# A new order for the last stage of a two-layer cross-attention kernel, and its second layer's key products at the start

## The chip, the cores and the metric

The kernel runs on one core of one Trainium2 chip. The metric is the time of one execution on the device, in microseconds (us). The core has a matrix engine (TensorE, PE in the profile), a vector engine (VectorE, DVE), a scalar engine (ScalarE, ACT), a general engine (GpSimd, POOL) and SyncE (SP), which here issues most DMA transfers. Each engine runs its own instructions in order and waits on semaphores for the others. TensorE reads from SBUF and writes into eight banks of PSUM.

## The reference

Two layers over x (4 batches of 1024 tokens, 256 columns) with a context of 77 rows per batch:

```python
# layer 0
x = x + tanh(g_xattn[0]) * attention(layernorm(x), ctx, ctx, mask)
x = x + tanh(g_ffn[0]) * (moe(n) + shared(n))          # n = layernorm(x); 8 experts, top 2, hidden 256
# layer 1: 16 query heads of 16 columns, one shared key and value head of 16 columns
q, k, v = n @ Wq + bq, ctx @ Wk + bk, ctx @ Wv + bv
x = x + tanh(g_xattn[1]) * (attention(q, k, v) @ Wo + bo)
x = x + tanh(g_ffn[1]) * (silu(n @ w_gate.T) * (n @ w_up.T)) @ w_down.T     # hidden 768, integer weights / 127
```

The kernel folds layer 1's attention into small per-batch tables that depend on the context and the weights alone: key-query products `kqT`, a bias `kbias`, and value-output products `vo`. Making these three is called the set-up below.

## The kernel before

**Stage 1** (to about 206 us) goes over eight groups of 512 tokens (`g`): layer 0's attention, the second layer norm, routing to experts, and the shared expert for part of the tokens. Rows go to the experts' places in DRAM by indirect DMA from GpSimd. Expert weights come in through three buffers `stage` (SyncE, L304) and are split into a high and a low part, on ScalarE (`expert_high`, L639) and VectorE. SyncE's queue in one step is: `store_late`, three weight loads, the x load of two steps on, `store_mid` of the step before; after the steps 0 and 1 a store of zeros into the spare expert rows (L291) stands once.

**Stage 2** (to about 395 us) runs 71 tiles of 128 rows through their experts. SyncE loads each tile and stores each result (`store_tile`, L381).

**The turn** (to about 467 us): the late half of the shared expert's tokens in three parts (`late_up`, `late_down`, v = 0 to 2), and the set-up (`keys`, `queries`, `outs` on TensorE, L1339 to L1357; copies on ScalarE). Its six inputs are loaded just ahead of the last `store_tile`. Meanwhile GpSimd gathers the expert results: `gather(b, c, tiles)`, L571, two indirect DMAs per 128 tokens, eight per chunk. It waits for all result stores.

**The last stage** (from about 472 us) goes over four batches `b` of two chunks `c` of 512 tokens (`u` = 2b + c). Per chunk TensorE makes six up products `up3` (gate into bank 0 or 2, up into bank 1 or 3; L1412, L1413) and the down products `down3` (L1432, L1433), 4 token tiles `j` by 6 hidden slices `k`, high and low part each, into banks 0 to 3. For each slice ScalarE makes the silu (`sl3`, L890), VectorE multiplies it with the up product (`hidden3`, L1881), ScalarE copies that as high part (`g3h`, L639), and the low part `g3l` is the difference: on VectorE (L1885) for the first three slices of a batch, on GpSimd (L589) for the other nine. There are two buffers `sl3`, so a silu waits for the low part two slices back. Beside this the next batch is made ready: `x2` (weighted sum of the gathered rows, VectorE L1804, in two halves of four instructions), `stats3` and `stats4` (layer-norm statistics, L1813, L1816), `rstd3` (GpSimd: a sum and a power), `shift3` (VectorE L1829), `norm3` and `norm4` (ScalarE), `t3` and `t4` (transposes), `scores3`, `score_max`, `softmax3`, `scaled_values`, `out3`, `residual3` (L1865), `n4_low` (L1876). `final` (L1894) reads the down products and so frees banks 0 to 3 for the next chunk.

The order on every engine is written out by hand in its loop over `b`; nothing reorders it. Before the change the first part of `down3` (slices 0 to 3, all tiles) waits for the sixth hidden product of its chunk:

```python
pe.wait_ge(sem("g3_done"), n + ML)
order = [(k, j) for k in range(ML - 2) for j in range(GT)]
```

Of the kernel before, what the change touches and what calls it, by code (L numbers as in the profile page):

```python
# [6 lines left out]
B, S, D, KV = 4, 1024, 256, 77  # L7
# [3 lines left out]
P = 128  # L11
# [26 lines left out]
def flamingo_kernel(nc, i, out):  # L38
    ctx = ExitStack()
    with ctx:  # L40
# [145 lines left out]
        wk = c1.put("wk", [P, KD, DH], F32)  # L186
        wv = c1.put("wv", [P, KD, P], F32)
        wqT = c1.put("wqT", [DH, D], F32)
        wo = c1.put("wo", [P, KD, D], F32)
        bqk = c1.put("bqk", [DH, 2], F32)  # L190
        bvr = c1.put("bvr", [P, 1], F32)
        kT = c1.put("kT", [DH, B, KV], F32)
        vT = c1.put("vT", [P, B, KV], F32)
        kqT = c1.put("kqT", [P, KD, B, KV], F32)
        kbias = c1.put("kbias", [KV, B], F32)
        vo = c1.put("vo", [97, B, D], F32)
        shift_sum = [cb.put(f"shift_sum{p}", [P, NG * 2 * GT], F32) for p in range(2)]
# [17 lines left out]
        sl3 = [a3.put(f"sl3{p}", [P, 512], F32) for p in range(2)]  # L215
# [27 lines left out]

        late_rows = nc.dram_tensor("late_rows", [NL, 2, P, KD * GT * P], F32, kind="Internal").ap()
# [32 lines left out]

        POOL_LOWS = ML - 3 + ML

        def low_of(n):  # L280

            b, m = n // (GB * ML), n % (GB * ML)
            return ("low_vector", 3 * b + m + 1) if m < 3 else ("low_pool", POOL_LOWS * b + m - 2)

# [4 lines left out]
        def _(sp):  # L289
# [46 lines left out]
            small(bs2f, i["bs2"].partition_broadcast(3))  # L336
            load_x(1, 1)
# [16 lines left out]
            sp.wait_ge(sem("filled"), 1)  # L354
            small(xs[SPARE:ROWS, :].rearrange("(a p) d -> p a d", p=P),
# [50 lines left out]

            sp.wait_ge(sem("y_mm_done"), NT)
            for dst, src in ((wk.rearrange("p k j -> p (k j)"), "wk"),
                             (wv.rearrange("p k j -> p (k j)"), "wv"), (wqT, "wqT"), (wo.rearrange("p k j -> p (k j)"), "wo"),
                             (bqk, "bqk"), (bvr, "bv")):  # L410
                small(dst, i[src], "l1_in")
            store_tile(NT - 1, (NT - 1) % 4)
            sp.wait_ge(sem("filled"), 3)
            for b in range(B):
                small(vo[96:97, b, :], i["bo"], "l1_in")
# [13 lines left out]
            load_late(1)  # L429
            load_a(1)  # L430
            load_late(2)
# [13 lines left out]
        def _(pool):  # L445
# [58 lines left out]
            rstd_of(0, 0, "n1_done")  # L504
            rstd_of(0, 1, "n1_done")
# [54 lines left out]
            pool.wait_ge(sem("y_mm_done"), NT)  # L560
            pool.wait_ge(sem("y_sum_done"), NT)
            pool.memset(vo[64:96, :, :], 0.0).then_inc(sem("filled"), 1)
# [24 lines left out]
            def low3(b, c, m):  # L587
                pool.wait_ge(sem("g3h_done"), (b * GB + c) * ML + m + 1)
                pool.tensor_tensor(g3l[:, m, :], sl3[m % 2], g3h[:, m, :], ALU.subtract).then_inc(sem("low_pool"), 1)  # L589

# [17 lines left out]
            rstd3(0, 2, "n3_done")  # L608
            for b in range(B):
# [4 lines left out]
                if nxt:  # L614
                    rstd3(0, u + 1, "n3_done")
                if more:
                    gather(b + 2, 0, range(2, GT))
                for m in range(3, ML):
                    low3(b, 0, m)
                if more:  # L620
                    gather(b + 2, 1, range(GT))
                low3(b, 1, 0)
                low3(b, 1, 1)
                if nxt:
                    rstd3(1, u, "n4_done")
                low3(b, 1, 2)
                low3(b, 1, 3)
                if nxt:
                    rstd3(1, u + 1, "n4_done")
                low3(b, 1, 4)  # L630
                low3(b, 1, 5)
                if more:
                    rstd3(0, u + GB, "n3_done")
# [3 lines left out]
        def _(act):  # L637
# [98 lines left out]

            def step(g, p, ffn=True, nxt=True):
# [10 lines left out]
                if nxt:  # L748
                    ln1_apply(g + 1, 1 - p, second)
                expert_high(g, 0)  # L750
# [14 lines left out]
                if ffn:  # L765
                    hidden_high(f, 3)
                expert_high(g, 1)
# [17 lines left out]
            softmax(0)  # L785
            step(0, 0, ffn=False)
# [94 lines left out]
            def hidden3(b, c, m, between=None):  # L881
# [3 lines left out]
                if n >= 2:  # L885
                    name, count = low_of(n - 2)
                    act.wait_ge(sem(name), count)
                else:
                    act.wait_ge(sem("hl_done"), MS * (NG + NL - 1) + MS - 1 + n)
                act.activation(sl3[m % 2], bank[:, 2 * (m % 2), :], ACT.Silu, scale=DEQ).then_inc(sem("sl3_done"), 1)  # L890
# [8 lines left out]
                copy(g3h[:, m, :], sl3[m % 2]).then_inc(sem("g3h_done"), 1)  # L899
# [15 lines left out]
            def keys_copy():  # L915
                act.wait_ge(sem("setup_mm"), 1)
                act.activation(kT.rearrange("j b s -> j (b s)"), bank[0:DH, 4, 0:B * KV], ACT.Identity, bias=bqk[:, 1:2])\
                    .then_inc(sem("setup_copied"), 1)
                act.activation(vT.rearrange("j b s -> j (b s)"), bank[:, 5, 0:B * KV], ACT.Identity, bias=bvr)\
                    .then_inc(sem("setup_copied"), 1)  # L920

            def setup_copy():
                act.wait_ge(sem("setup_mm"), 2)
                for m in range(KD):
                    copy(kqT[:, m, :, :].rearrange("p b s -> p (b s)"), bank[:, 6 + m, 0:B * KV])\
                        .then_inc(sem("setup_copied"), 1)
                copy(kbias, bank[0:KV, 6, 400:400 + B]).then_inc(sem("setup_copied"), 1)
                act.wait_ge(sem("setup_mm"), 3)
                act.wait_ge(sem("filled"), 3)
                for h in range(2):  # L930
                    copy(vo[0:KV, 2 * h:2 * h + 2, :].rearrange("p b d -> p (b d)"), bank[0:KV, 5 - h, :])\
                        .then_inc(sem("setup_copied"), 1)

# [6 lines left out]
            keys_copy()  # L940
            late_silu(0, 3)
            late_high(0, 3)
            setup_copy()
# [26 lines left out]
            for b in range(B):  # L970
# [8 lines left out]
                if b == 0:  # L979
                    copy_n4(1)  # L980
                elif nxt:
                    copy_n3(u)
                hidden3(b, 0, 3, nxt and (norm3, u + 1, first))
                if b == 0:
                    copy_n3(u)
# [17 lines left out]
        def _(pe):  # L1003
# [149 lines left out]

            def step(g, b, bn, p, ffn=True, nxt=True):
# [5 lines left out]
                if ffn:  # L1160
                    up(f, 1)
                else:
                    keep_warm(3)
# [14 lines left out]
                else:  # L1178
                    keep_warm(6)
# [15 lines left out]
            keep_warm(5)  # L1195
# [4 lines left out]
            pe.wait_ge(sem("bias_ready"), 2)  # L1200
            for g in range(1, NG):
# [16 lines left out]
            def tables():  # L1218
                pe.wait_ge(sem("ge_done"), 2)
                pe.wait_ge(sem("filled"), 2)  # L1220
# [114 lines left out]
            def keys():  # L1335
                pe.wait_ge(sem("l1_in"), 16 * 10)
                pe.wait_ge(sem("xTl_done"), NT)
# [748 lines left out]
```

## Time and profile before

| | us |
|---|---|
| median of 3 runs | 677.69 (677.11 to 680.73) |
| profiled execution | 678.5 |
| its span, first to last instruction | 676.7 |
| TensorE busy | 616.5 (91% of the span) |
| VectorE busy | 424.9 (63%) |
| ScalarE busy | 377.2 (56%) |
| GpSimd busy | 294.7 (44%) |

Busy shares are means over stages with different limits. TensorE's busy time counts matmuls from start to modelled end, and they overlap in its pipeline, so sums of single durations are longer than the time they take together. An idle stretch is put down to the instruction that released it. The profile also tells the clock that TensorE was granted: full speed is 2.4 GHz, the lower level 1.2 GHz.

### The profile page before, as it was taken

The page shows a single profiled execution, that of the slowest core. Times are in us where ns is not written, and L with a number is a line of the kernel's source. Part 1 is how long each engine was busy: PE and PEld are TensorE (multiplying, and loading weights), DVE is VectorE, ACT ScalarE, POOL GpSimd, SP SyncE. Part 2 cuts the span into 40 slices and gives each one's busy share as a digit, 9 for nine tenths or more (in the row PEclk, how much of TensorE's full clock was granted, in tenths as well). Part 3 has the DMA queues.
Part 4 walks back from the last instruction along what each step waited for, and adds up shares of the span by engine and source line. Part 5 has one row for each costly group of instructions (what it writes and reads, how often), then busy time and mean ns, then how long its engine had stood idle before and what let it go on. Part 6 is the DMA issues. An engine that isn't in the chain of part 4 may idle for free.

```text
span 676.7 us, 12755 instructions
## 1 busy us (share of the span) xinstructions
PE 616.5 (91%) x3602; PEld 507.0 (75%) x3602; DVE 424.9 (63%) x1255; ACT 377.2 (56%) x836; POOL 294.7 (44%) x376
## 2 busy tenths in 40 slices
PE   6788889898998999999999999997897988989986
PEld 5476768786766888888888877876675766867875
DVE  3567677884765666666666644658648738836432
ACT  3577888786634555555555542553745544555532
POOL 4126366564361354322332347744464574225033
PEclk8889899898999999999999999999998999999899
DMA  5335445554086833333333249120130421000000
GB/s 151 122 109 187 150 156 187 195 172 140 25 288 215 277 105 106 104 105 108 103 108 104 73 161 339 57 69 20 43 95 0 133 79 40 32 0 32 32 31 32
DMA packets 57775, 75.85 MB, mean 112 GB/s; under 512 B 7201, under 2 KB 47340, under 8 KB 57452
## 3 DMA queue, kind: packets, MB, share of 16 engines
q1 hardware_dynamic: 50364, 55.89, 25.4%
q0 software_dynamic: 7344, 19.14, 8.7%
q8 instruction: 33, 0.54, 0.3%
q14 instruction: 34, 0.28, 0.1%
HBM read 43.68 MB, written 31.33 MB: 111 GB/s over the span
## 4 chain that ended last, share of the span: by engine, by line
PE 52%; DVE 14%; issue 9%; ACT 9%; POOL 8%; DMA 4%; SPq 3%; POOLq 0%; ACTq 0%; DVEq 0%
PE bank L1069 11%; PE bank L1071 10%; PE bank L1070 10%; DVE sl L1881 3%; PE bank L1432 3%; PE bank L1433 3%; PE bank L1252 2%; PE bank L1243 2%; POOL yr L571 2%; ACT sl L890 2%; PE bank L1412 2%; PE bank L1413 2%; DVE xa L1804 2%; PE bank L1375 2%; POOL rows_by_expert L490 1%
## 5 line engine op out<-in xcount | busy, mean ns | idle before, releaser
L527 POOL TENSOR_TENSOR yg<-yg,b 128x256 f32<-128x256 f32 x71 | 52.3, 737 | 115.5 <-ACT yg L639 115.4
L1412 PE MATMUL bank<-n4Th,wint 128*128 128x512 f32 x192 | 79.7, 415 | 10.7 <-DVE sl L1881 5.7
L1765 DVE TENSOR_TENSOR hb<-bank,b 128x512 f32<-128x512 f32 x71 | 49.1, 692 | 59.3 <-PE bank L1071 58.9
L490 POOL DMA_INDIRECT rows_by_expert<-n,pos x64 | 64.4, 1007 | 48.3 <-DVE pos L1649 31.9
L1413 PE MATMUL bank<-n4Tl,wint 128*128 128x512 f32 x192 | 77.5, 404 | 0.0
L589 POOL TENSOR_TENSOR g3l<-sl,g3h 128x512 fp32r<-128x512 f32 x36 | 46.5, 1292 | 64.1 <-ACT g3h L639 64.0
L639 ACT ACTIVATE hTh<-bank 128x256 fp32r<-128x256 f32 x71 | 27.3, 384 | 82.0 <-PE bank L1252 82.0
L571 POOL DMA_INDIRECT yr<-expert_out,out_row x64 | 63.0, 985 | 22.1 <-issue 18.1
L1432 PE MATMUL bank<-wint,g3h 128*128 128x256 f32 x192 | 50.6, 302 | 12.1 <-DVE sl L1881 12.1
L639 ACT ACTIVATE g3h<-sl 128x512 fp32r<-128x512 f32 x60 | 37.8, 629 | 42.2 <-DVE sl L1881 31.3
L1881 DVE TENSOR_TENSOR sl<-bank,sl 128x512 f32<-128x512 f32 x48 | 32.9, 685 | 37.9 <-ACT sl L890 37.7
L1069 PE MATMUL bank<-w13h,xTh 128*128 x142 | 56.4, 397 | 0.2 <-DVE xTl L1772 0.2
L1071 PE MATMUL bank<-w13h,xTl 128*128 x142 | 56.0, 394 | 0.0
L1070 PE MATMUL bank<-w13l,xTh 128*128 x142 | 55.7, 393 | 0.0
L1069 PE MATMUL bank<-n2Th,wsh 128*128 128x256 f32 (+1 forms) x128 | 44.3, 346 | 12.2 <-DVE x L1590 10.0
L1412 PEld LDWEIGHTS bank<-n4Th,wint 128*128 128x128 f32 x192 | 36.9, 192 | 22.9 <-DVE sl L1881 9.0
L1432 PEld LDWEIGHTS bank<-wint,g3h 128*128 128x128 f32 x192 | 38.2, 199 | 15.2 <-DVE sl L1881 14.4
L1433 PE MATMUL bank<-wint,g3l 128*128 128x256 f32 x192 | 48.3, 290 | 0.0
L1069 PE MATMUL bank<-w2h,hTh 128*128 x142 | 45.8, 323 | 0.3 <-DVE hTl L1769 0.3
L890 ACT ACTIVATE sl<-bank 128x512 f32<-128x512 f32 x48 | 28.3, 590 | 27.1 <-PE bank L1413 25.0
L1413 PEld LDWEIGHTS bank<-n4Tl,wint 128*128 128x128 f32 x192 | 37.1, 193 | 8.1
L1071 PE MATMUL bank<-n2Th,wsl 128*128 128x256 f32 (+1 forms) x128 | 41.7, 326 | 0.0
(259 smaller groups left out, 1806.0 us busy)
## 6 DMA issues: line engine op xcount, KB each, us to landing
xg<-rows_by_expert SPq DMA_DIRECT2D x71, 128.0 KB, 2.0
expert_out<-yg SPq DMA_DIRECT2D x71, 128.0 KB, 1.7
stage<-in_wexp SPq DMA_DIRECT2D x24, 256.0 KB, 3.6
xin<-in_x SPq DMA_DIRECT2D x8, 512.0 KB, 4.0
x_shared<-x SPq DMA_DIRECT2D x8, 512.0 KB, 3.2
xa<-x_shared SPq DMA_DIRECT2D x4, 1024.0 KB, 10.5
out<-ost SPq DMA_DIRECT2D x8, 512.0 KB, 2.9
wint<-in_wint POOLq DMA_DIRECT2D x3, 768.0 KB, 9.6
```

The source lines that it names most:

```text
L490: pool.indirect_dma_start(out=xs, out_offset=bass.IndirectOffsetOnAxis(ap=pos[p][:, k, j:j + 1], axis=0), in_=n2[p][:, j, :], in_offset=No ...
L527: pool.tensor_tensor(yg[s], yg[s], b2[:, bass.ds(e, 1), :].rearrange("p a d -> p (a d)"), ALU.add)\
L571: pool.indirect_dma_start(out=yr[:, c, k, j, :], out_offset=None, in_=ys, in_offset=bass.IndirectOffsetOnAxis(ap=out_row[:, b * GB + c, k, ...
L639: return act.activation(dst, src, ACT.Copy)
L1069: mm(o, ah, bh, start=first, stop=False)
L1070: mm(o, ah, bl, start=False, stop=False)
L1071: return mm(o, al, bh, start=False, stop=final)
L1412: mm(o, s, n4Th[c][:, k, :], start=(k == 0), stop=False)
L1413: last = mm(o, s, n4Tl[c][:, k, :], start=False, stop=(k == KD - 1))
L1432: mm(bank[:, j, 0:D], g3h[:, k, t], wdv[:, k, :], start=(k == 0), stop=False)
L1433: last = mm(bank[:, j, 0:D], g3l[:, k, t], wdv[:, k, :], start=False, stop=(k == ML - 1))
L1881: tt(sl3[m % 2], bank[:, 2 * (m % 2) + 1, :], sl3[m % 2], ALU.mult).then_inc(sem("g3_done"), 1)
```

## The change

It has three parts.

1. The set-up moves to the start. Its six inputs are loaded ahead of the second x load; `keys`, `queries` and `outs` replace the small products `keep_warm` around step 0, with their copies on ScalarE. The tables are stored to DRAM by SyncE after step 1 (it first loads the bias row and waits for it), since their place in SBUF later holds expert weights, and loaded back after stage 2.
2. At the turn the last result store no longer has loads ahead of it, and the loads of xa(1) and of the third late part wait until the gathers of chunk 0 and chunk 1 have landed.
3. In the last stage all low parts are made on VectorE, `sl3` has three buffers, the down products begin with token tiles 0 and 1 once the fifth hidden product is done, the gathers and `rstd3` of GpSimd stand without low parts between them, and `x2`, `stats3`, `shift3`, `residual3` and `t3` take other places.

The core of the diff:

```diff
@@ SyncE @@
             small(bs2f, i["bs2"].partition_broadcast(3))
+            for dst, src in ((wk..., "wk"), (wv..., "wv"), (wqT, "wqT"), (wo..., "wo"), (bqk, "bqk"), (bvr, "bv")):
+                small(dst, i[src], "l1_in")
             load_x(1, 1)
...
             step(1, 1)
             sp.wait_ge(sem("filled"), 1)
+            small(vo0[96:97, :, :], i["bo"].unsqueeze(1).broadcast_to([1, B, D]), "bo_in")
+            sp.wait_ge(sem("setup_copied"), 7)
+            sp.wait_ge(sem("bo_in"), 16)
+            small(kq_kept, kq0..., "l1_out")
+            small(kb_kept, kb0, "l1_out")
+            small(vo_kept, vo0..., "l1_out")
...
+            store_tile(NT - 1, (NT - 1) % 4)
             sp.wait_ge(sem("y_mm_done"), NT)
-            for dst, src in ((wk..., "wk"), ...): small(dst, i[src], "l1_in")
-            store_tile(NT - 1, (NT - 1) % 4)
+            sp.wait_ge(sem("l1_out"), 48)
+            small(kqT..., kq_kept, "l1_back")
...
             load_late(1)
+            sp.wait_ge(sem("gathered0"), 128)
             load_a(1)
+            sp.wait_ge(sem("gathered1"), 128)
             load_late(2)
@@ TensorE @@
             scores_back(0)
-            keep_warm(5)
+            keys()
...
-                    keep_warm(3)
+                    queries()
...
-                    keep_warm(6)
+                    outs()
...
-                    pe.wait_ge(sem("g3_done"), n + ML)
-                    order = [(k, j) for k in range(ML - 2) for j in range(GT)]
+                    pe.wait_ge(sem("g3_done"), n + ML - 1)
+                    order = [(k, j) for half in (range(0, 2), range(2, GT)) for k in range(ML - 2) for j in half]
...
+                    if (k, j) == (0, 2):
+                        pe.wait_ge(sem("g3_done"), n + ML)
...
-                if nxt and b:
+                if nxt:
                     t3(u)
-                up3(b, 0, 3)
-                if nxt and b == 0:
-                    t3(u)
-                for m in range(4, ML):
+                for m in range(3, ML):
                     up3(b, 0, m)
@@ ScalarE @@
             softmax(0)
+            keys_copy()
             step(0, 0, ffn=False)
...
-                if n >= 2:
-                    name, count = low_of(n - 2)
-                    act.wait_ge(sem(name), count)
+                if n >= 3:
+                    act.wait_ge(sem("low3_done"), n - 2)
@@ GpSimd @@
                 if more:
-                    gather(b + 2, 0, range(2))
...
-                for m in range(3, ML):
-                    low3(b, 0, m)
...
+                    gather(b + 2, 0, range(GT))
+                    gather(b + 2, 1, range(GT))
+                    rstd3(0, u + GB, "n3_done")
```

SyncE's queue after step 1 of stage 1 before: `stage` are the weights of the next step, `xin` an x load, `x_shared` the store of step 0's rows, `late_rows` the stores of the late tokens.

```order
L297 DMA xin_93<-in_x 128x4x256
L309 DMA x_shared<-x_101 128x4x256
L291 DMA rows_by_expert<-zeros 128x8x256
L317 DMA late_rows<-n2Th 256x1x256
L317 DMA late_rows<-n2Tl 256x1x256
L304 DMA stage_98<-in_wexp 128x512
```

The same place after the change:

```order
L297 DMA xin_93<-in_x 128x4x256
L309 DMA x_shared<-x_101 128x4x256
L291 DMA vo_189<-in_bo 1x4x256
L291 DMA kq_kept<-kq_187 128x616
L291 DMA kb_kept<-kb_188 77x4
L291 DMA vo_kept<-vo_189 97x1024
L291 DMA rows_by_expert<-zeros 128x8x256
L317 DMA late_rows<-n2Th 256x1x256
L317 DMA late_rows<-n2Tl 256x1x256
L304 DMA stage_98<-in_wexp 128x512
```

Four transfers now stand between the store of step 0's rows and the zeros; SyncE waits between the first and the second of them.

VectorE ahead of the last stage's first hidden products, before (`sl` is the hidden product, `n4Tl` is `n4_low`, `xa<-yr` is `x2`, `nb` is `shift3`):

```order
L1920 SCALAR_TENSOR_TENSOR xa_193<-bank,gains,xa_193 128x512
L1804 SCALAR_TENSOR_TENSOR xa_192<-yr,gate_all,xa_192 128x256 x4
L1876 TENSOR_TENSOR n4Tl_203<-bank,n4Th_201 128x512 x2
L1829 SCALAR_TENSOR_TENSOR nb_222<-mv_218,rs_224 128x4
L1881 TENSOR_TENSOR sl_205<-bank,sl_205 128x512
```

and after:

```order
L1918 SCALAR_TENSOR_TENSOR xa_196<-bank,gains,xa_196 128x512
L1825 SCALAR_TENSOR_TENSOR nb_226<-mv_222,rs_228 128x4
L1872 TENSOR_TENSOR n4Tl_206<-bank,n4Th_204 128x512 x2
L1800 SCALAR_TENSOR_TENSOR xa_195<-yr,gate_all,xa_195 128x256 x8
L1809 BN_STATS st_220<-xa_195 128x6 x4
L1812 BN_AGGR mv_222<-st_220 128x2 x4
L1878 TENSOR_TENSOR sl_208<-bank,sl_208 128x512
```

The shift moved ahead of the subtractions, and the whole weighted sum with its statistics now stands between them and the first hidden product.

VectorE at the end of batch 0, from the sixth hidden product of its second chunk, before (`ost` is `final`):

```order
L1881 TENSOR_TENSOR sl_206<-bank,sl_206 128x512
L1876 TENSOR_TENSOR n4Tl_203<-bank,n4Th_201 128x512 x2
L1813 BN_STATS st_216<-xa_193 128x6 x4
L1816 BN_AGGR mv_218<-st_216 128x2 x4
L1804 SCALAR_TENSOR_TENSOR xa_193<-yr,gate_all,xa_193 128x256 x4
L1894 SCALAR_TENSOR_TENSOR ost_195<-bank,fgain,xa_191 128x512 x2
```

and after:

```order
L1878 TENSOR_TENSOR sl_210<-bank,sl_210 128x512
L1872 TENSOR_TENSOR n4Tl_206<-bank,n4Th_204 128x512 x2
L1883 TENSOR_TENSOR g3l<-sl_210,g3h 128x512
L1800 SCALAR_TENSOR_TENSOR xa_196<-yr,gate_all,xa_196 128x256 x8
L1809 BN_STATS st_220<-xa_196 128x6 x4
L1812 BN_AGGR mv_222<-st_220 128x2 x4
L1892 SCALAR_TENSOR_TENSOR ost_198<-bank,fgain,xa_194 128x512 x2
```

A low part and four more instructions of the weighted sum came in ahead of `final`.

## Rows read from the trace of the kernel before

**Rows 1.** Chain that ended last, first 70 us: start, us, what.
```profile
24.50 1.53 PE bank L1055 x4
...
58.86 0.55 SPq L291
...
62.27 5.91 DMA stage<-in_wexp
```

**Rows 2.** The same chain at the turn, 395 to 430 us.
```profile
395.26 0.43 SPq L291
...
398.11 2.04 DMA expert_out<-yg
...
401.08 1.09 POOL yr L571
...
425.56 0.16 DVE nb L1829
...
429.76 0.50 PE bank L1069
```

**Rows 3.** The gathers of L571, from the view of that line.
```profile
DMA to landing us min/median/max: 2.7/2.8/7.0
```

**Rows 4.** Windows, one per batch: busy PE, PEld, DVE, ACT, POOL; clock, DMA, GB/s.
```profile
471.88:529.00 57.12, 49.59 (x257) 40.00 (x257) 36.28 (x88) 29.51 (x54) 32.14 (x33) 0.94 0.15 45
529.00:583.30 54.30, 47.58 (x250) 37.78 (x249) 36.22 (x90) 29.71 (x54) 30.73 (x32) 0.97 0.25 77
583.30:634.40 51.10, 47.25 (x252) 38.29 (x250) 28.61 (x70) 29.26 (x54) 15.28 (x15) 0.97 0.06 21
634.40:676.70 42.30, 34.83 (x194) 29.14 (x192) 14.51 (x22) 15.06 (x26) 11.58 (x9) 1.00 0.11 38
```

**Rows 5.** Waits of TensorE from 466 us: us in total, times, longest.
```profile
PE bank L1432 <- DVE sl L1881: 12.1, 8, 2.4
PE bank L1412 <- DVE sl L1881: 5.7, 6, 1.9
PE bank L1412 <- DVE n4Tl L1876: 3.9, 1, 3.9
PE bank L1367 <- DVE n4Tl L1876: 2.2, 1, 2.2
```

**Rows 6.** Windows, just after the first up product's wait.
```profile
472.00:476.00 4.00, 4.00 (x12) 3.10 (x13) 0.51 (x1) 1.14 (x3) 1.67 (x2) 0.60 0.31 98
```

**Rows 7.** Timeline of VectorE at the start: start, us, what, idle before.
```profile
12.79 1.40 DVE L1515 BATCH_NORM_STATS2 st<-xin 128x6 f32<-128x256 f32 x4 [6.76 <-DMA xin<-in_x]
...
20.04 0.47 DVE L1550 TENSOR_REDUCE negmax<-bank 128x4 f32<-128x308 f32 x1
```

**Rows 8.** TensorE's groups by line, 402 to 419 us: busy us, mean ns.
```profile
L1357 PE MATMUL bank<-wo,vT 128*77 128x256 f32 x16 | 3.7, 383 | 0.0
...
L1348 PE MATMUL bank<-kT,wqT 16*128 16x308 f32 x4 | 1.3, 444 | 0.0
```

**Rows 9.** Windows, one chunk's down products alone.
```profile
647.68:653.60 5.92, 5.92 (x49) 5.75 (x49) 0.75 (x1) 0.61 (x1) 1.38 (x2) 1.00 0.00 0
```

**Rows 10.** VectorE's groups by line from 466 us: busy us, mean ns, idle before.
```profile
L1804 DVE SCALAR_TENSOR_TENSOR xa<-yr,gate_all,xa 128x256 f32<-128x256 f32 x40 | 18.8, 530 | 0.0
L1813 DVE BATCH_NORM_STATS2 st<-xa 128x6 f32<-128x256 f32 x48 | 16.7, 410 | 0.0
L1894 DVE SCALAR_TENSOR_TENSOR ost<-bank,fgain,xa 128x512 f32<-128x512 f32 x16 | 11.6, 748 | 15.9 <-PE bank L1433 15.5
...
L1885 DVE TENSOR_TENSOR g3l<-sl,g3h 128x512 fp32r<-128x512 f32 x12 | 8.2, 683 | 0.0
...
L1829 DVE SCALAR_TENSOR_TENSOR nb<-mv,rs 128x4 f32<-128x4 f32 x13 | 7.5, 575 | 3.4 <-POOL rs L584 3.4
```

**Rows 11.** Timeline of GpSimd, gathers beside low parts on VectorE.
```profile
436.17 1.60 POOL L571 DMA_INDIRECT yr<-expert_out,out_row  x1 [0.20 <-issue]
...
446.84 0.94 POOL L571 DMA_INDIRECT yr<-expert_out,out_row  x1 [0.30 <-issue]
```

More of the change, by code:

```diff
@@ L214, in flamingo_kernel @@
         n4Tl = [a3.put(f"n4Tl{c}", [P, KD, GT * P], F32R) for c in range(GB)]
-        sl3 = [a3.put(f"sl3{p}", [P, 512], F32) for p in range(2)]
+        sl3 = [a3.put(f"sl3{p}", [P, 512], F32) for p in range(3)]
         g3h = a3.put("g3h", [P, ML, 512], F32R)
@@ L405, in _ @@
                 store_tile(t, t % 4)
+            store_tile(NT - 1, (NT - 1) % 4)
             sp.wait_ge(sem("y_mm_done"), NT)
[L408 to L411, printed above, removed]
-            store_tile(NT - 1, (NT - 1) % 4)
-            sp.wait_ge(sem("filled"), 3)
-            for b in range(B):
-                small(vo[96:97, b, :], i["bo"], "l1_in")
+            sp.wait_ge(sem("l1_out"), 48)
+            small(kqT.rearrange("p k b s -> p (k b s)"), kq_kept, "l1_back")
+            small(kbias, kb_kept, "l1_back")
+            small(vo.rearrange("p b d -> p (b d)"), vo_kept, "l1_back")
             def load_a(b):
@@ L504, in _ @@
             rstd_of(0, 0, "n1_done")
+            pool.wait_ge(sem("shift0"), 1)
+            pool.memset(vo0[64:96, :, :], 0.0).then_inc(sem("filled"), 1)
+            pool.wait_ge(sem("filled"), 1)
             rstd_of(0, 1, "n1_done")
@@ L735, in route_exp, with keys_copy, queries_copy, outs_copy @@
                 act.activation(elog, dlog, ACT.Exp).then_inc(sem("elog_done"), 1)
+            def keys_copy():
+                act.wait_ge(sem("setup_mm"), 1)
+                act.activation(kT.rearrange("j b s -> j (b s)"), bank[0:DH, 2, 0:B * KV], ACT.Identity, bias=bqk[:, 1:2])\
+                    .then_inc(sem("setup_copied"), 1)
+                act.activation(vT.rearrange("j b s -> j (b s)"), bank[:, 3, 0:B * KV], ACT.Identity, bias=bvr)\
+                    .then_inc(sem("setup_copied"), 1)
+            def queries_copy():
+                act.wait_ge(sem("setup_mm"), 2)
+                for m in range(KD):
+                    copy(kq0[:, m, :, :].rearrange("p b s -> p (b s)"), bank[:, m, 0:B * KV])\
+                        .then_inc(sem("setup_copied"), 1)
+                copy(kb0, bank[0:KV, 0, 400:400 + B]).then_inc(sem("setup_copied"), 1)
+            def outs_copy():
+                act.wait_ge(sem("setup_mm"), 3)
+                act.wait_ge(sem("filled"), 1)
+                for h in range(2):
+                    copy(vo0[0:KV, 2 * h:2 * h + 2, :].rearrange("p b d -> p (b d)"), bank[0:KV, 3 - h, :])\
+                        .then_inc(sem("setup_copied"), 1)
             def step(g, p, ffn=True, nxt=True):
@@ L766, in step @@
                     hidden_high(f, 3)
+                else:
+                    outs_copy()
                 expert_high(g, 1)
@@ L913, in late_high @@
                 copy(lhh[:, m, :], lsil[m % 2]).then_inc(sem("hh_done"), 1)
[L915 to L932, printed above, removed]
             late_silu(0, 0)
@@ L1991, in _ @@
                 hidden3(b, 0, 3)
-                low3(b, 2)
+                low3(b, 0, 2)
+                if more:
+                    x2(u + GB, (0,))
                 hidden3(b, 0, 4)
+                low3(b, 0, 3)
+                if more:
+                    x2(u + GB, (1,))
                 hidden3(b, 0, 5)
+                low3(b, 0, 4)
+                low3(b, 0, 5)
+                if more:
+                    stats3(u + GB)
                 if nxt:
```

169 lines of the change are left out of this document (81 added, 88 removed).

## The prediction, made before the changed kernel had run

> **What bounds the kernel now.** I read the chain of waits first, then the windows by batch, then TensorE's waits in the last stage. The chain shows three stretches where TensorE is not the bound, and the change touches all three.
>
> At the start a slow chain runs through all engines, and at 58 us SyncE's queue is on it: the 1 MB store of zeros and two more stores go out ahead of step 2's weights, whose first load is issued at 62.27 and lands 5.91 later, with ScalarE waiting [rows 1]. At the turn to the last stage the chain runs over six small loads (from 395.26), the last result store (398.11), the first row gather (401.08) [rows 2] and the landing of the eighth gather, 7.0 after its issue where 2.8 is usual [rows 3]. In the last stage (from 471.88) the four batches take 57.1, 54.3, 51.1 and 42.3 us, of which TensorE is busy 49.6, 47.6, 47.3 and 34.8 [rows 4]. There it waits 12.1 us in 8 pieces ahead of the down products, 5.7 in 6 pieces inside the up products, 3.9 once ahead of the first up product and 2.2 once ahead of a transpose [rows 5]. The granted clock is below full in three of these batches [rows 4]; just after the 3.9 us idle it averages 0.60 over 4 us [rows 6], so it is at 1.2 GHz for most of them, and 1.6 us of work is missing. I count four such stretches, two in the first batch and one each in the next two, and take 1.5 for each.
>
> **The change part by part.** Times are against the profiled execution, 678.5 us (span 676.7). The median of the runs is 677.69, so 0.8 comes off at the end.
>
> *The set-up of the second attention moves to the start.* Four terms, all losses, since the chain there has no slack behind it.
> (a) Six loads now go out ahead of the second x load. VectorE waits for that load until 12.79 and then works without a pause to its row maximum at 20.04 [rows 7], which releases the first softmax. At their old place the same six issues take 2.85 [rows 2]. From below, half of it hides in a transfer queue that is full anyway; from above it is all of it and a little. I take 2.0 (1.2 to 2.9), in the middle, as nothing in the trace tells the ends apart.
> (b) The query products (four pieces, 1.3 busy [rows 8], plus single columns, about 2 in all) replace three warm-up products ahead of the value products. Some 1.1 of that is ScalarE's copy, which the value products await anyway: 0.9. The value products took 1.53 here [rows 1], half clock; at that clock the query products would cost 2.7. I take 0.9 (0.2 to 2.7).
> (c) The output products (3.7 busy [rows 8]) replace six warm-up products in a gap of about 3 us, and their two copies stand ahead of a weight copy on ScalarE: 1.0 (0.6 to 1.3).
> (d) After step 1 SyncE issues the bias row, waits for its landing, and issues three stores (0.71 MB by their shapes) before the zeros at 58.86 and step 2's weights at 62.27 [rows 1]. The trace has no wait of SyncE on so small a load; the nearest landing is the 2.04 of the last result store [rows 2], and with three issues that is 3.3. By bytes: about 2.3 MB went out from 58.86 to 68.18 [rows 1], 0.25 MB per us, so 0.71 MB is 2.9. As both overlap in part, the weights come some 3.7 later; 0.5 of it is slack at a later wait: 3.2 (1.5 to 5).
> Queued behind SyncE's wait are the zeros, stores, weights and x load of step 2; ScalarE, and behind it everybody, waits for the weights. Sum 7.1 (3.5 to 11).
>
> *What that frees at the turn.* TensorE loses about 7.5 us of set-up products, but the gathers decide there, so most of it is not gained. Without six loads ahead of it the last store goes out at about 396.2 and the first gather at about 399.2 instead of 401.08 [rows 2]. The second and third big loads now wait for gathers, so the eighth gather should land near the usual 2.8 [rows 3], and TensorE's next shared-expert part starts 6.0 earlier. But VectorE's shift at 425.56 waits for a power on GpSimd that stands behind all sixteen gathers; it moves by only 2.8, and with it the product at 429.76 by 2.6 [rows 2]. In between TensorE idles 3.9 in one piece, as long as the idle ahead of rows 6. With half of 1.5 off, the gain is 1.9 (0.5 to 3.4).
>
> *The last stage.*
> (e) Down products begin when the fifth hidden product is done, on banks the sixth doesn't use; 16 of 48 products (a third of 5.92 [rows 9], 2.0) then cover the sixth. No GpSimd subtraction is left in front of them. Of the 12.1 I keep 3.9: 0.8 twice in first halves, where VectorE does half a weighted sum ahead of the sixth hidden product, and 0.75 three times in second halves, for the last low part. Gain 8.2.
> (f) The waits inside up products come mostly from the second halves, where VectorE also did two half sums (4 times 0.53 each) and two shifts, which take 0.58 on average though they handle four numbers per partition, as some run beside a GpSimd subtraction [rows 10]. Both sums and that delay leave, some 5; five low parts come in, 5 times 0.6 (0.68 less the overlap [rows 10]). So VectorE gains about 2 per second half, and of the 5.7 I keep 0.3: gain 5.4.
> (g) The subtraction that releases the first up product no longer has half a sum ahead of it, but a shift that waits for GpSimd: 1.5 of the 3.9 gained.
> (h) Then, however, the whole sum of the fourth chunk and its statistics, 8 times 0.53 and 4 times 0.41 less overlap [rows 10], some 5.0, stand ahead of the first hidden product, which TensorE's third up product awaits: 1.6 lost. The transposes for the next batch move ahead of the fourth up product, which so far filled part of their wait: 2.2 becomes 3.7, 1.5 lost.
> (i) At the end of batches 0 and 1 the sum and statistics of a chunk stand ahead of the step that frees the banks for the next up products. From the sixth hidden product VectorE needs 1.3 (a wait on copies), 1.8 (two subtractions and a low part, 0.68 each less overlap), 4.9, and 0.75 for that step [rows 10]: 8.7. TensorE meanwhile has 6.0 of work (down products and transposes). 2.7 lost, twice: 5.4.
> (j) Half clock: the four stretches (6.0) go with their waits; I put in two new ones, after (h) and (i). Gain 3.0 (0 to 6).
> Sum: -8.2 -5.4 -1.5 +3.1 +5.4 -3.0 = -9.6 (-13 to -6). The 36 low parts that VectorE takes over cost nothing in batches 2 and 3, where it has 22.5 and 27.8 us free [rows 4]; in 0 and 1 their cost is in (e) to (i).
>
> Of the gathers there is a bound the other way. The gather at 436.17, beside a low part on VectorE, took 1.60; the one at 446.84, beside another, 0.94, the usual time [rows 11]. [...]
>
> Total: 678.5 + 7.1 - 1.9 - 9.6 = 674.1; against the median 677.69 that is **673.3 us**.
>
> **The rivals.**
> *Slower: weighted sums held up by late gathers.* In batches 0 and 1 half a sum now stands ahead of the fifth hidden product and waits for the eighth gather of two batches on, which GpSimd begins only near the batch's start. Eight pitches of 1.25 and a landing of 2.8 [rows 3, 11] bring it to about 12.3 after that start, one us after VectorE gets there. In batch 1 the load of x and an output store run beside it. If it lands like the slow one, after 7.0 [rows 3], the down products come 4.2 later and a half clock follows: 5.7. In batch 1 alone: 679.0; in both: 684.7. It turns the gain into a loss from 4.4 of such waiting. For it: that slow landing. Against: it came under some 7 MB of traffic, here it is 2.5.
> *Gathers starved by low parts*: a gather beside a low part takes 0.65 more, as at 436.17 [rows 11]; four of them in each of batches 0 and 1 make 5.2: 678.5.
> *Half clock after every new stall* (the 3.9, the 1.6 and 3.7, both 2.7): 0.75 and three times 1.5 more: 678.5. Rows 6 speak for it; against it, the waits of 2.2 to 2.4 now (the one ahead of a transpose among them) are not all followed by a fall.
> *A cheap start*: lower bounds in (a) to (d), 3.5 lost: 669.7. For it: data may flow in (d) while SyncE waits.
> *Down products by halves do nothing*, if the low parts come too late on VectorE: (e) loses half, 677.4.
>
> **How the numbers follow.** Forecast 0.55 (own range 669.5 to 677); cheap start 0.14; half clock 0.12; late gathers 0.08; starved gathers 0.05; down products without effect 0.06. Bounds and rivals give 668.0 to 680.0, with 2 in 10 outside. About 0.5% (3.4 us) is what a measurement here can tell from no change. Faster by more (under 674.3): 0.36 of the forecast, the cheap start and little else, 0.51. Slower by more (above 681.1): late gathers twice, or two rivals together, 0.10. Within: 0.39.
>
> **What would show it.** Right: step 2's weights land some 7 later than before, TensorE's waits ahead of down products fall below 4, the first up product runs some 4 later than at 471.88, and VectorE's sum stands behind waits of 2 to 3 at the ends of batches 0 and 1. Wrong: a start that slips under 4 or over 10, a wait on gathers in the first halves, or half clock in more than three stretches of the last stage.

## The result, and the profile after

The changed kernel takes **703.63 us** (median of 10 runs, 700.89 to 709.12), the kernel before in the same comparison 679.34 (677.11 to 681.23): ratio **1.0366**, 95% interval 1.0338 to 1.0394. It is 24 us slower; the forecast was 673.3, range 668.0 to 680.0. The profiled execution took 709.07 (span 706.9) and is one of the two longest, so sums made in it come out some 5 us above the medians.

Three marks divide the span: the last expert result leaves GpSimd at 424.51 (395.39 before), the first up product of the last stage starts at 510.53 (471.88 before), and the span ends at 706.9 (676.7 before). So up to the end of stage 2 the kernel loses 29.1, at the turn 9.5, and in the last stage it gains 8.45. The prediction had +7.1, -1.9 and -9.6. The last stage did about what was forecast; the other two did not.

The chain of waits from 67 to 97 us shows the first loss (start, us, what; compare [rows 1]):

```profile
67.84 2.79 DMA vo<-in_bo
70.70 0.34 SPq L291
71.08 0.41 SPq L291
71.53 0.26 SPq L291
71.83 4.83 SPq L291
76.71 10.92 SPq L317
87.67 0.97 SPq L317
88.69 6.95 DMA stage<-in_wexp
```

The wait for the bias row and the three stores (70.70 to 71.79) take 3.95 from 67.84 on, near the 3.3 that the prediction gave them. But then SyncE needs 4.83 to issue the zeros and 10.92 to issue one 256 KB store; before, these took 0.55 and 1.30. Step 2's weights, behind them in the queue, land at 95.64 instead of 68.18, and ScalarE waits 21.69 for them instead of 3.19. Windows of that stretch (busy PE, PEld, DVE, ACT, POOL; clock, DMA share, GB/s):

```profile
78.00:80.00 2.00, 0.00 (x0) 0.00 (x0) 0.00 (x0) 0.00 (x0) 0.32 (x2) 0.57 0.99 348
80.00:82.00 2.00, 0.00 (x0) 0.00 (x0) 0.00 (x0) 0.00 (x0) 0.00 (x0) 0.50 0.47 162
82.00:84.00 2.00, 0.00 (x0) 0.00 (x0) 0.00 (x0) 0.00 (x0) 0.00 (x0) 0.50 0.06 23
84.00:86.00 2.00, 0.00 (x0) 0.00 (x0) 0.00 (x0) 0.00 (x0) 0.00 (x0) 0.50 0.06 27
88.00:92.00 4.00, 0.00 (x0) 0.00 (x0) 0.00 (x0) 0.00 (x0) 0.00 (x0) 0.50 0.70 237
```

From 80 us on no compute engine works, and from 82 us the transfers move 23 to 27 GB/s at a share of 0.06. The share is a mean over the 16 transfer engines: 0.06 is what one busy engine and fifteen idle ones give. At that rate the 388 KB of the 97-row tile `vo0` take about 15 us (an estimate).

The same tile comes back at the turn. Timeline of SyncE there (start, us, what):

```profile
426.59 0.22 SPq L291 DMA_DIRECT2D vo<-vo_kept  x1
426.86 3.38 SPq L429 DMA_DIRECT2D xa<-x_shared  x1
430.28 5.42 SPq L321 DMA_DIRECT2D n4Th<-late_rows  x1
435.75 11.85 SPq L321 DMA_DIRECT2D n4Tl<-late_rows  x1
```

Behind the reload three issues take 3.38, 5.42 and 11.85 (0.40 to 0.58 before). The load of x issued at 426.86 is on the chain for 27.47, and the first weighted sum waits for it until 454.42. Its issue was over at 430.24, ahead of the two long ones, so here it is the load itself that lands late; at the start the weights were late because SyncE issued them only at 88.69. TensorE stands still ahead of its next shared-expert product (timeline, with the idle time before it in brackets):

```profile
458.61 0.77 PE L1069 MATMUL bank<-n4Th,wsh 128*128 128x512 f32 x1 [16.20 <-DVE xa L1918]
```

In the last stage, the waits of TensorE by line (busy us, mean ns, idle before and for whom):

```profile
L1411 PE MATMUL bank<-n4Th,wint 128*128 128x512 f32 x192 | 80.2, 418 | 9.1 <-DVE ost L1892 6.1 <-DVE n4Tl L1872 2.6
...
L1432 PE MATMUL bank<-wint,g3h 128*128 128x256 f32 x192 | 48.5, 293 | 4.4 <-DVE sl L1878 2.3 <-DVE g3l L1883 2.1
```

The down products (L1432) wait 4.4, where [rows 5] had 12.1. The up products (L1411) no longer wait for hidden products; what they wait for is the step that frees the banks (`final`, L1892), 6.1. The windows by batch, the last two together, against [rows 4]:

```profile
510.53:567.83 57.30, 49.96 (x257) 40.36 (x257) 42.34 (x113) 31.31 (x58) 22.53 (x26) 0.94 0.15 47
567.83:619.88 52.05, 46.26 (x248) 36.80 (x248) 38.64 (x99) 29.37 (x54) 22.00 (x25) 1.00 0.26 82
619.88:706.90 87.02, 81.44 (x440) 67.21 (x440) 50.01 (x97) 43.02 (x78) 3.97 (x5) 0.98 0.09 31
```

The first batch gained nothing (57.30 against 57.12), the second 2.25, the last two 6.4 (93.4 before): the gain is largest where no sums and statistics for later batches are in the way.

### The profile page after: what moved, and what is told of

It reads as the page before. It is cut to its first block, busy times and chain, and to the rows that moved or that the text cites. A ratio compares the mean times of both kernels' runs of the same rounds, so it can differ in the third digit from the quotient of the medians.

```text
span 706.9 us, 12704 instructions
## 1 busy us (share of the span) xinstructions
PE 619.1 (88%) x3574; PEld 506.6 (72%) x3574; DVE 438.9 (62%) x1291; ACT 377.0 (53%) x836; POOL 252.3 (36%) x340
## 4 chain that ended last, share of the span: by engine, by line
PE 53%; DVE 15%; ACT 8%; DMA 8%; issue 7%; POOL 5%; SPq 4%; POOLq 0%; ACTq 0%; DVEq 0%
PE bank L1069 11%; PE bank L1071 10%; PE bank L1070 10%; DMA xa<-x_shared 4%; PE bank L1411 3%; PE bank L1412 3%; PE bank L1276 2%; DVE xa L1800 2%; PE bank L1267 2%; SPq L291 2%; SPq L317 2%; PE bank L1432 2%; PE bank L1374 1%; PE bank L1433 1%; ACT sl L913 1%
## 5 line engine op out<-in xcount | busy, mean ns | idle before, releaser
L1411 PE MATMUL bank<-n4Th,wint 128*128 128x512 f32 x192 | 80.2, 418 | 9.1 <-DVE ost L1892 6.1
L582 POOL DMA_INDIRECT yr<-expert_out,out_row x64 | 64.9, 1014 | 21.4 <-issue 18.7
L1411 PEld LDWEIGHTS bank<-n4Th,wint 128*128 128x128 f32 x192 | 37.6, 196 | 21.0 <-DVE ost L1892 7.3
L1432 PE MATMUL bank<-wint,g3h 128*128 128x256 f32 x192 | 48.5, 293 | 4.4 <-DVE sl L1878 2.3
L591 POOL TENSOR_SCALAR ve<-mv 128x4 f32<-128x4 f32 x16 | 6.6, 414 | 122.8 <-DVE mv L1812 109.8
L1433 PE MATMUL bank<-wint,g3l 128*128 128x256 f32 x192 | 46.1, 281 | 0.0
L1070 PE MATMUL bank<-n2Tl,wsh 128*128 128x256 f32 (+1 forms) x128 | 41.2, 322 | 0.0
```

The costliest lines, as they stand in the source:

```text
L582: pool.indirect_dma_start(out=yr[:, c, k, j, :], out_offset=None, in_=ys, in_offset=bass.IndirectOffsetOnAxis(ap=out_row[:, b * GB + c, k, ...
L1070: mm(o, ah, bl, start=False, stop=False)
L1411: mm(o, s, n4Th[c][:, k, :], start=(k == 0), stop=False)
L1432: mm(bank[:, j, 0:D], g3h[:, k, t], wdv[:, k, :], start=(k == 0), stop=False)
L1433: last = mm(bank[:, j, 0:D], g3l[:, k, t], wdv[:, k, :], start=False, stop=(k == ML - 1))
```

## The experiments

**The theory.** The 97-row tile runs through one transfer engine both ways, and what SyncE sends behind it is late, as it is issued late or lands late. The rival is what the prediction had: bytes, and the wait for the bias row. First, the tile as two transfers, both ways:

```diff
-            small(vo_kept, vo0.rearrange("p b d -> p (b d)"), "l1_out")
+            small(vo_kept[0:96, :], vo0[0:96, :, :].rearrange("p b d -> p (b d)"), "l1_out")
+            small(vo_kept[96:97, :], vo0[96:97, :, :].rearrange("p b d -> p (b d)"), "l1_out")
...
-            small(vo.rearrange("p b d -> p (b d)"), vo_kept, "l1_back")
+            small(vo[0:96, :, :].rearrange("p b d -> p (b d)"), vo_kept[0:96, :], "l1_back")
+            small(vo[96:97, :, :].rearrange("p b d -> p (b d)"), vo_kept[96:97, :], "l1_back")
```

> The changed kernel with one difference: the 97-row tile of the layer-1 set-up (97 partitions of 4 KB, 388 KB) goes to DRAM, and comes back, as two transfers of 96 rows and of 1 row. Theory (one transfer engine): 97 rows go through a single one of the 16 engines, since in the changed kernel the rate stays at 23 to 29 GB/s and the DMA share at 0.06 to 0.07 for the last 6 us of that store, and whatever SyncE issues behind it stands still. Then step 2's weights come some 18 us earlier, the wait of ScalarE for them (21.69) falls under 5, the gap of 16.2 us on TensorE in the turn falls under 5, and the time is about 676 (672 to 681). Rival (bytes and SyncE's wait): the cost is the 0.7 MB and the wait for the bias row, both unchanged here, so the time stays at 704 (701 to 707).

Measured: 679.78, ratio 1.0001 (0.9978 to 1.0024). The same bytes in two pieces give back 23.9 us, the whole loss. Its queue on SyncE, and ScalarE's wait for the weights:

```profile
71.12 0.69 SPq L291 DMA_DIRECT2D vo_kept<-vo  x2
71.86 0.39 SPq L291 DMA_DIRECT2D rows_by_expert<-zeros  x1
72.30 0.87 SPq L317 DMA_DIRECT2D late_rows<-n2Th  x1
```
```profile
81.66 0.63 ACT L636 ACTIVATE w13h<-stage 128x512 fp32r<-128x512 f32 x1 [8.10 <-DMA stage<-in_wexp]
```

The two issues behind the tile take 0.39 and 0.87 (4.83 and 10.92 with the tile in one piece). The weights' wait is 8.10, above the 5 expected, and the time is 4 us above the 676 expected: the rest of the start cost more than thought (below). The gap at the turn is 3.23, and the three loads of x there land after at most 8.1. With only the store split (the first three lines of that diff):

> The changed kernel with only the store of the 97-row tile split in 96 rows and 1 row; the reload is still one transfer of 97 rows. Theory (one transfer engine, twice): the first stage gains its 18 us, the turn keeps its gap of about 16 us on TensorE: about 686 (682 to 690), some 10 above the kernel with both split. Rival (the gap in the turn is there because all comes late from the first stage, or from the new waits of SyncE on the gathers): same time as with both split, 676; the other rival (bytes): 704.

Measured: 690.2, ratio 1.0186 (1.0125 to 1.0247). The reload alone costs 10.4 us. SyncE stands again, but the load of x was issued just ahead of that; it lands after 27.38, and TensorE waits (chain, SyncE, TensorE):

```profile
408.35 27.38 DMA xa<-x_shared
```
```profile
411.38 15.22 SPq L321 DMA_DIRECT2D n4Th<-late_rows  x1
```
```profile
440.01 0.77 PE L1070 MATMUL bank<-n4Th,wsh 128*128 128x512 f32 x1 [16.12 <-DVE xa L1919]
```

So the gap of 16 us in the turn is not an effect of lateness, nor of SyncE's new waits on the gathers, which stand in both kernels. To price such a transfer by itself, the kernel before got one:

```diff
+            small(spill[0:97, :].rearrange("p (a d) -> p a d", a=4),
+                  zeros[0:97, :].unsqueeze(1).broadcast_to([97, 4, D]), "spill_out")
```

> The kernel before with one store more: behind the store of zeros, ahead of step 2's weights, SyncE sends 97 partitions of 4 KB of zeros (388 KB) to a buffer that nothing reads. Theory (one transfer engine): 97 has no divisor up to 16 but 1, so it runs on one engine at about 25 GB/s, some 15 us; what is issued behind it stands still, step 2's weights come 12 to 17 later and the time is about 694 (690 to 698). Rival (bytes): 388 KB at the 0.25 MB per us that the kernel before moves there are 1.6, so 681 to 682.

> The same with 98 partitions instead of 97 (392 KB, 4 KB more). Theory (the number of engines is the largest one up to 16 that divides the rows): 98 is 14 times 7, so 14 engines share it and it costs 1 to 2, about 681 (679 to 682.5). Rival (a number of rows that is no multiple of 16 goes through one engine): as with 97 rows, 694.

Measured: 97 rows 698.21, ratio 1.0294 (1.0254 to 1.0333); 98 rows 681.01, ratio 1.0033 (1.0009 to 1.0057). One row more makes the store 17 us cheaper. The issue behind it, with 97 and with 98 rows:

```profile
59.53 17.17 SPq L318 DMA_DIRECT2D late_rows<-n2Th  x1
```
```profile
59.88 1.38 SPq L318 DMA_DIRECT2D late_rows<-n2Th  x1
```

With 97 rows the rate falls to 24 GB/s at a share of 0.07 (72 to 76 us), as in the changed kernel. The rows, not the bytes, decide, and not by multiples of 16: 98 is none. The Trainium skill ("DMA: Bandwidth & Descriptors", section "Why a DMA increments its semaphore by 16 and not by 1") states that a transfer from SyncE is spread over the largest number of engines up to 16 that divides the slowest dimension of both sides, and names 127 partitions as a case of one engine. By that rule 97, a prime, goes through one engine, 98 (14 times 7) through 14 and 96 through all 16. These runs agree in their times: 698.21 with 97 rows, 681.01 with 98, and 679.78 for the changed kernel with 96 and 1. The number of engines itself shows only in the share of 0.06 to 0.07 with 97 rows.

**The rest of the start.** With the tile in two parts the first silu of step 1 still comes 9.2 late (49.32 against 40.13), where the prediction had 3.9 for loads, queries and outs together. One suspect is the clock: warm-up products of the kernel before had been replaced.

```diff
             keys()
+            keep_warm(10)
             pe.wait_ge(sem("ctxr_in"), 16)
```

> The kernel with both transfers of the 97-row tile split, and ten small warm-up products on TensorE behind the key products, where the kernel before had ten. Theory (half clock): in the changed kernel TensorE stands idle 2.76 us ahead of the first softmax transposes and runs at a granted clock of 0.50 from 24 to 40 us, through values, transposes, scores and outs (14 us of products that would take half as long); with the products the clock is full there from about 28 us on, and step 1 begins 4 to 5 us earlier: some 4 under the kernel with both parts split. Rival (the added products and copies are the chain, not the clock): 0 to 1 above it.

Measured: 678.64, ratio 0.9982 (0.9956 to 1.0008); the interval overlaps that of the kernel without them, so the time leaves it open. In the traces step 1's first silu is at 46.46, 2.9 earlier. Windows of 24 to 32 us of the changed kernel, and of this one:

```profile
24.00:28.00 4.00, 4.00 (x17) 2.87 (x15) 0.23 (x1) 2.84 (x7) 0.00 (x0) 0.50 0.52 188
28.00:32.00 4.00, 3.65 (x8) 2.38 (x8) 1.19 (x3) 1.29 (x4) 0.00 (x0) 0.50 0.01 2
```
```profile
24.00:28.00 4.00, 3.96 (x23) 2.97 (x21) 0.98 (x4) 3.96 (x10) 0.00 (x0) 0.93 0.55 182
28.00:32.00 4.00, 2.42 (x10) 1.57 (x8) 3.21 (x12) 1.17 (x3) 0.80 (x2) 0.50 0.34 115
```

The products hold the clock to 28 us and no longer; my expectation that it would stay full fell. Nor does it always take them: the kernel with only the store split has the same start without them, and in its profiled execution the clock was 0.76 from 24 to 28 and the first silu at 45.85. So the half clock costs some 3 us here, but which executions have it is not set by these products alone. Next, what was left in SyncE's queue, in the kernel with the ten products:

```diff
             step(0, 0, store=False)
+            sp.wait_ge(sem("filled"), 1)
+            small(vo0[96:97, :, :], i["bo"].unsqueeze(1).broadcast_to([1, B, D]), "bo_in")
             step(1, 1)
...
+            step(2, 0)
             sp.wait_ge(sem("setup_copied"), 7)
             sp.wait_ge(sem("bo_in"), 16)
             small(kq_kept, kq0.rearrange("p k b s -> p (k b s)"), "l1_out")
```

> The kernel with the 97-row tile in two parts and the warm-up products; SyncE issues the bias row one step earlier and the stores of the set-up's results behind step 2's weights instead of ahead of them. Theory: the rest of the jam (step 2's weights come 4.9 later than the rest of the step in the kernel with two parts, of which SyncE's wait for the bias row is 2.84) is that queue, so 4 to 5 are gained: about 674 (672.5 to 675.5). Rival (what is left is transfer time of 0.7 MB, or comes from the slower first step): 677 to 679.

Measured: 674.79, ratio 0.9911 (0.9877 to 0.9946), as expected (0.9982 without this move). Step 2's third silu is at 75.01, 5.8 after that of the kernel before and no later than the step itself; of the delay 2.3 comes back in step 3, whose loads now stand behind the stores. Then the x load:

```diff
+            load_x(1, 1)
             for dst, src in ((wk.rearrange("p k j -> p (k j)"), "wk"),
...
                 small(dst, i[src], "l1_in")
-            load_x(1, 1)
```

> The kernel with the later stores, and the second x load issued ahead of the six loads of the set-up instead of behind them. Theory (queue): VectorE's statistics of it start 1.6 earlier, at 12.8 as in the kernel before (14.4 in the changed kernel), and the first softmax with them; the key products, which need the six loads, come no later than the scores. Rival (the transfer engines are full there anyway, so the order of issue moves the statistics by under 0.5).

Measured, in a single execution: 677.68, and the statistics start at 12.40 (14.45 with the later stores alone). So the queue was the cause of that slip. But step 1's first silu is at 46.70 against 46.43: the first softmax came earlier and the products behind it did not. There the key and value products ran at half clock (2.24 and 2.18 against 1.22 and 1.32), and their copies on ScalarE, ahead of the next transposes, waited for them. Whether the earlier load would pay at full clock stays open.

**The last stage by itself**, on the kernel before, with the set-up left at the turn:

```diff
-        sl3 = [a3.put(f"sl3{p}", [P, 512], F32) for p in range(2)]
+        sl3 = [a3.put(f"sl3{p}", [P, 512], F32) for p in range(3)]
...
-                    pe.wait_ge(sem("g3_done"), n + ML)
-                    order = [(k, j) for k in range(ML - 2) for j in range(GT)]
+                    pe.wait_ge(sem("g3_done"), n + ML - 1)
+                    order = [(k, j) for half in (range(0, 2), range(2, GT)) for k in range(ML - 2) for j in half]
...
```

> The kernel before with only the new order of the last stage (low parts on VectorE, three silu buffers, down products by halves, the new places of sums, statistics and gathers); the set-up of the second attention stays at the turn, and SyncE's loads are not delayed. Theory: the last stage gains what it gained in the changed kernel, where it took 196.4 us from its first up product on against 204.8 before, and the wait ahead of that product falls too: about 669 (667 to 671.5). Rival: part of that gain needs the other half of the change (loads that wait for the gathers, tables that are ready early), so that it is half or less: 674 or more.

Measured: 668.08, ratio 0.9838 (0.9798 to 0.9879). The last stage takes 197.0 (196.4 in the changed kernel, 204.8 before) and needs nothing of the other half. Without the halves:

```diff
-                    pe.wait_ge(sem("g3_done"), n + ML - 1)
-                    order = [(k, j) for half in (range(0, 2), range(2, GT)) for k in range(ML - 2) for j in half]
+                    pe.wait_ge(sem("g3_done"), n + ML)
+                    order = [(k, j) for k in range(ML - 2) for j in range(GT)]
```

> The kernel with only the new last stage, but its down products wait for the sixth hidden product and run over all four token tiles at once, as in the kernel before. Theory (the halves carry the gain): behind the sixth up product TensorE waits for silu (0.59) and multiplication (0.69) again, some 1.3 in each of eight places, less where transposes cover it: 6 to 9 us above the kernel with only the new last stage, so about 676. Rival (the low parts decide when a down product can run, the order by halves does nothing): 668, as without this edit.

Measured: 680.82, ratio 1.0013 (0.9986 to 1.0040). The last stage takes 206.5, 9.5 more, and the down products' waits are back:

```profile
L1405 PE MATMUL bank<-wint,g3h 128*128 128x256 f32 x192 | 50.4, 302 | 15.0 <-DVE sl L1852 15.0
```

Without the halves the whole gain is gone: the rest of the new order alone is no faster than the kernel before. Whether the halves would gain as much in the old order was not run. Next, term (i), the sums that stood ahead of the step that frees the banks:

```diff
-                if more:
-                    x2(u + GB + 1)
-                    stats3(u + GB + 1)
                 final(b * GB + 1)
                 if nxt:
                     n4_low(u + 1)
+                if more:
+                    x2(u + GB + 1, (0,))
```

> The kernel with only the new last stage; the weighted sum and statistics of the second chunk, which stood ahead of the step that frees the banks at the end of batches 0 and 1 (and ahead of the first hidden product at the start), are spread as in the kernel before: half a sum behind that step, half behind the first hidden product, the statistics behind the second. Theory: the two waits of 2.54 on that step and the half clock after them (about 0.9 each) go, 5 to 6.5 us: about 662 (660.5 to 664). Rival (VectorE is full in batches 0 and 1, the work comes out late somewhere else): the same waits stand in the first halves, and it is 667 to 669.

> As the kernel with the later sums, and in batch 0 the transposes for the next batch stand behind the fourth up product again, as in the kernel before. Theory: that product fills part of the wait of 3.31 ahead of them, which falls under 2.3, and the clock stays full behind it: 1 to 2.5 under the kernel with the later sums, about 660.5. Rival (what the transposes wait for comes so late that the product behind them waits as long, or the scores they lead to): no change.

Measured: 669.97, ratio 0.9865 (0.9830 to 0.9899), and with the transposes later 668.11, ratio 0.9838 (0.9795 to 0.9880). Neither differs from the kernel with only the new last stage. Each wait of 2.54 shrank to three of about 0.5, but the gain was given back. Timelines of GpSimd and VectorE in batch 1 (with the later transposes):

```profile
532.64 0.23 POOL L573 TENSOR_SCALAR ve<-mv 128x4 f32<-128x4 f32 x1 [10.67 <-DVE mv L1794]
...
534.20 1.09 POOL L564 DMA_INDIRECT yr<-expert_out,out_row  x1 [0.20 <-issue]
```
```profile
540.90 1.67 DVE L1782 SCALAR_TENSOR_TENSOR xa<-yr,gate_all,xa 128x256 f32<-128x256 f32 x4 [4.32 <-DMA yr<-expert_out,out_row]
```

GpSimd has issued four of eight gathers and waits 10.67 for statistics that are now made later; the other four come behind, VectorE waits 4.32 for them ahead of the fifth hidden product, and TensorE 3.87. That is the prediction's rival of late gathers, brought about by my own edit. All eight gathers ahead of that wait:

```diff
                 if more:
-                    gather(b + 2, 0, range(2))
+                    gather(b + 2, 0, range(GT))
                 if nxt:
                     rstd3(0, u + 1, "n3_done")
                 if more:
-                    gather(b + 2, 0, range(2, GT))
                     gather(b + 2, 1, range(GT))
```

> The kernel with the later sums and the transposes behind the fourth up product; on GpSimd all eight gathers that the first weighted sum of a batch needs now stand ahead of the power for the second chunk, which waits for that chunk's statistics (in the kernel with the later sums it stood behind four of them, GpSimd waited 10.67 there, and VectorE 4.32 for the gathers). Theory: the waits of 3.86 and 1.83 ahead of the sixth hidden product's down products go, and the half clock after them: about 662.5 (660.5 to 665). Rival (the power now comes late, its shift stands ahead of the fourth hidden product): a wait of 2 to 3 in its place, 666 to 668.

Measured: **662.75**, ratio 0.9750 (0.9719 to 0.9782), the fastest of all. The down products' waits fall to 2.4, and the first batch, which had gained nothing, takes 55.84 at a clock of 0.97:

```profile
L1409 PE MATMUL bank<-wint,g3h 128*128 128x256 f32 x192 | 48.3, 292 | 2.4 <-DVE g3l L1864 2.1 <-DVE sl L1859 0.4
```
```profile
472.95:528.79 55.84, 51.68 (x272) 41.73 (x273) 41.89 (x106) 32.33 (x61) 29.31 (x31) 0.97 0.26 75
```

## Why the prediction was wrong

The step that failed is **(d)**, and with it the working of the turn. (d) priced the store of the 97-row tile by its bytes ("0.25 MB per us, so 0.71 MB is 2.9") and put 3.2 for all the stores; the working of the turn put the reload at nothing, without a reason. A rate read from transfers of 128 partitions was used for one of 97. Splitting the tile gives back 23.9 us, 10.4 of them by the reload. Nothing else in the prediction is of that size; without this one the sum of its other misses leaves the kernel where it was before (679.78).

Two of the signs of being wrong that it named showed: a start that slips over 10, and a wait on gathers in a first half (below). By its own steps:

- **(a)** x load: statistics at 14.36 against 12.79, so 1.6 late where 2.0 stood. That the six issues cause it is shown (12.40 with the load first).
- **(b), (c)**: 1.9 forecast, some 7.4 in the profiled run (9.0 at step 2's first silu, less (a)), but 2.7 in that of the kernel with only the store split, whose start is the same. The clock was weighed for the query products alone; it held back everything behind them as well. The values took 3.78 (2.58 before), the transposes 1.94 (1.06), the scores 3.70 (1.94). Part of this is the set-up's own products and copies; how much stays open, as the clock there differs between executions.
- **(d)** once the tile is in two parts: 4.9 (third silu of step 2 13.5 late, its first 8.6), where 3.2 (1.5 to 5) stood. Shown by moving the stores: it goes.
- **The start as a whole**, once the tile is in two parts: the last expert result is 15.9 late in the profiled execution (411.33 against 395.39), where 7.1 (3.5 to 11) stood. The terms above make 13.5 of it; the other 2.4 come later and stay open.
- **The turn** once the tile is in two parts: first up product 73.26 after the last expert result against 76.49, a gain of 3.2 where 1.9 (0.5 to 3.4) stood.
- **(e)** down waits 12.1 to 4.4, forecast 3.9. Shown to be the halves' work.
- **(f)** waits on hidden products inside up products: gone, forecast 0.3. The shifts took 0.58 on average before, 1.22 to 1.27 beside a GpSimd subtraction and 0.16 otherwise; now that there is no such subtraction, they take 0.16. **(g)** 3.89 to 2.57, forecast 1.5 less.
- **(h)** the transposes wait 3.31, forecast 3.7. The 1.6 ahead of the third up product did not show: TensorE ran at half clock there and was slow enough.
- **(i)** two waits of 2.54, forecast 2.7 twice. Shown by moving the sums, once GpSimd's order was moved with them; the gathers' new place alone was not run.
- **(j)** less than half: busy time lost to a lower clock, summed over windows of 4 us, is 4.6 in the last stage (6.0 before), a gain of 1.3 to 1.4 where 3.0 (0 to 6) stood. It falls again behind the new waits, as the rival of half clock had it, though not behind both ends in the changed kernel's trace.

Of the rivals, the late gathers were real, but small in this kernel: in batch 1 VectorE waits 1.78 for them and TensorE 1.33 ahead of the down products behind; in the kernel with only the new last stage VectorE waits 0.3.

```profile
580.52 1.67 DVE L1800 SCALAR_TENSOR_TENSOR xa<-yr,gate_all,xa 128x256 f32<-128x256 f32 x4 [1.78 <-DMA yr<-expert_out,out_row]
```

Gathers starved by low parts did not show: the 32 gathers of the changed kernel's last stage, where every low part is on VectorE, took 0.95 in the median and 1.31 at most. The slower side of the forecast held no case in which a transfer is slow by its shape, and so 0.10 for all of it was too little.

## What to carry to other kernels

Before a transfer is priced by bytes, read its slowest dimension on both sides and find the largest divisor up to 16; for a tile with an odd row for a bias or for ones, send that row by itself. A slow transfer is not only late itself: the queue that issued it can stand still, and a load behind it can land late although it was issued in time, so its price is paid by whatever is queued behind it. When work is moved on one engine, move what the other engines wait for with it: the later sums paid only after GpSimd's order was changed as well.

## What the runs showed that was not expected

- SyncE's issue of a transfer, 0.3 to 1.8 us in the kernel before but for one of 3.17, took 10.92, 11.85, 15.22 and 17.17 behind a transfer on one engine. The first issue behind it is not always the one that stands: 4.83 and 10.92 in turn at the start, 3.38, 5.42 and 11.85 at the turn.
- With one transfer engine busy (a share of 0.06 to 0.07) 23 to 27 GB/s move here, and 388 KB that way cost 19.3 us of the kernel's time at the start and 10.4 at the turn, where 392 KB on more engines cost 2.1.
- The same instructions at the start ran at a clock of 0.50 in one kernel's profile and 0.76 in another's (24 to 28 us), with 3.5 us between them at step 1 (49.32 and 45.85).
